# A graph layer with a mixture of experts: node-tile work per group, or in one loop per pass

## The edit

The ticks of a pass are taken in one loop after its six groups, from the count of complete tiles before its first group to the count after its last. In the last pass they stay behind every group, and the work after that is unchanged. The body of a tick is unchanged.

```diff
+        def ticks_of_step(eng, it, tick):
+            before = field(eng, group_code(eng, it * RING), 2)
+            now = field(eng, group_code(eng, it * RING + (RING - 1)), 3)
+            with eng.If(now > before):
+                with eng.Fori(before, now) as t:
+                    t = a_tile(t)
+
+                    def behind(k, stage):
+                        with eng.If(t > k - 1):
+                            stage(nc.s_assert_within(t - k, 0, NT - 1 - k,
+                                                     skip_runtime_bounds_check_because="the branch holds it above zero"))
+                    tick(t, behind)
+
...
                 for q in range(RING):
                     ahead = q + LEAD
                     indices(it + ahead // RING, ahead % RING, first and ahead < RING)
-                    ticks_of_group(act, group_code(act, it * RING + q), tick)
+                ticks_of_step(act, it, tick)
             step(0, True)
             with act.Fori(1, STEPS - 1) as it:
                 step(it, False)
-            it = STEPS - 1
             for q in range(LASTQ):
-                ticks_of_group(act, group_code(act, it * RING + q), tick)
+                ticks_of_group(act, group_code(act, (STEPS - 1) * RING + q), tick)
             last_ticks(act, tick)
...
-                    ticks_of_group(dve, c, tick)
+                    if final:
+                        ticks_of_group(dve, c, tick)
+                if not final:
+                    ticks_of_step(dve, it, tick)
...
-                    ticks_of_group(pe, c, tick)
+                    if final:
+                        ticks_of_group(pe, c, tick)
+                if not final:
+                    ticks_of_step(pe, it, tick)
```

## The computation

```python
deg_out = jnp.clip(segment_sum(ones, src, n), 1.0)
deg_in = jnp.clip(segment_sum(ones, dst, n), 1.0)
h = feats * rsqrt(deg_out)[:, None]
m = segment_sum(h[src], dst, n) * rsqrt(deg_in)[:, None]
x = m @ W_gc + b_gc + (feats @ W_res + b_res)
core = moe_ff(x, Wg, bg, w1, b1, w2, b2)      # top 2 of 64, 256 -> 512 -> 256
y = x + core
out = layernorm(feats + batchnorm(y) * gamma + beta)
```

## Baseline

| | |
|---|---|
| median of 3 runs | 3749.3 us (3738.79 to 3757.83) |
| the profiled execution: own time / span | 3744.76 / 3743.0 us |
| mean granted TensorE clock | 0.757 of full speed |
| busy: TensorE products, weight loads | 2119.7 us (57%), 1747.8 us (47%) |
| busy: GpSimd, VectorE, ScalarE | 2073.9 (55%), 1248.9 (33%), 394.5 us (11%) |
| instructions | 45147 |
| instruction queue q14 | 238 packets, 1.95 MB |

### Profiler output for the unedited kernel

One profiled execution on the slowest core, in us unless ns is written; L12 is line 12 of the kernel. 1 busy time (PEld: TensorE's weight loads), 2 busy tenths in 40 slices (PEclk: granted clock), 3 DMA queues, 4 the chain that ended last, 5 costly groups with the idle time before them and its releaser, 6 DMA issues.

```text
span 3743.0 us, 45147 instructions
## 1 busy us (share of the span) xinstructions
PE 2119.7 (57%) x10214; PEld 1747.8 (47%) x10263; DVE 1248.9 (33%) x3095; ACT 394.5 (11%) x1350; POOL 2073.9 (55%) x2118
## 2 busy tenths in 40 slices
PE   7933434344445455555645554556556788788741
PEld 7922333233334344444434443445444677677631
DVE  9921111112222233323333333334335112222276
ACT  0010000000000000000000000001101222222203
POOL 1056666666666666666656554545551556666632
PEclk6556667677777777777877777778787889899866
DMA  6043333332322222322322222222221445455441
GB/s 234 0 136 87 90 89 90 88 90 84 88 83 79 82 85 85 87 82 82 86 76 85 78 79 69 78 65 75 80 64 40 139 126 168 155 170 156 139 138 69
DMA packets 205309, 362.59 MB, mean 97 GB/s; under 512 B 43336, under 2 KB 126070, under 8 KB 205054
## 3 DMA queue, kind: packets, MB, share of 16 engines
q0 software_dynamic: 93888, 230.63, 21.4%
q1 hardware_dynamic: 104058, 123.31, 10.4%
q10 hardware_dynamic: 7108, 6.43, 0.5%
HBM read 328.57 MB, written 57.52 MB: 103 GB/s over the span
## 4 chain that ended last, share of the span: by engine, by line
issue 28%; another core or an unknown queue 24%; PE 16%; DVE 10%; DVEq 8%; POOL 6%; DMA 2%; POOLq 2%; ACT 1%; ACTq 1%; PEld 0%; PEldq 0%; SPq 0%
PE bank L1173 6%; POOL ring L494 4%; PE bank L1213 3%; PE bank L1153 3%; POOL y L510 2%; DVEq L285 2%; PE bank L1282 1%; PE bank L1288 1%; DVEq L867 1%; DVE slots L875 1%; DVE acc L1066 1%; DVE dstq L859 1%; DMA stage<-y 1%; DVEq L304 1%
## 5 line engine op out<-in xcount | busy, mean ns | idle before, releaser
L467 POOL DMA_INDIRECT ring<-table,ring_idx x792 | 798.8, 1009 | 525.2 <-issue 231.3
L467 POOL DMA_INDIRECT stage<-table,ring_idx x776 | 782.6, 1009 | 479.2 <-issue 263.4
L1173 PE MATMUL bank<-ring,hot 128*128 128x257 f32 x1056 | 275.4, 417 | 199.6 <-DVE hot L861 150.7
L1173 PEld LDWEIGHTS bank<-ring,hot 128*128 128x128 f32 x1056 | 218.6, 212 | 247.7 <-issue 133.3
L971 DVE TENSOR_TENSOR acc<-acc,bank 128x257 f32 x196 | 83.0, 423 | 743.9 <-remote 557.3
L1173 PE MATMUL bank<-stage 128*128 128x257 f32 x1040 | 267.4, 414 | 90.9 <-DVE stage L861 50.6
L1173 PEld LDWEIGHTS bank<-stage 128*128 128x128 f32 x1040 | 213.4, 209 | 136.4 <-DVE stage L861 59.1
L510 POOL DMA_INDIRECT y<-ring,slot_idx x192 | 192.3, 1002 | 115.8 <-issue 95.6
L494 POOL DMA_INDIRECT ring<-nodes,slot_idx x192 | 198.3, 1033 | 96.3 <-issue 71.0
L1282 PEld LDWEIGHTS bank<-ring,stage 128*128 128x128 f32 x1984 | 241.4, 199 | 17.2 <-issue 11.7
L1282 PE MATMUL bank<-ring,stage 128*128 128x128 f32 x1984 | 244.5, 283 | 7.6 <-DVE ring L1023 4.5
(11 more groups left out here) (233 smaller groups left out, 2773.1 us busy)
## 6 DMA issues: line engine op xcount, KB each, us to landing
stage<-in_L_gnn_w_dram SPq DMA_DIRECT2D x128, 512.0 KB
ring<-table,ring_idx POOLq DMA_INDIRECT x792
y<-zeros SPq DMA_DIRECT2D x49, 256.0 KB, 2.3
stage<-y SPq DMA_DIRECT2D x14, 896.0 KB, 7.3
stage<-table,ring_idx POOLq DMA_INDIRECT x776
stage<-in_L_gnn_b_dram SPq DMA_DIRECT2D x64, 128.0 KB
nodes<-yS ACTq DMA_DIRECT2D x49, 128.0 KB
xs<-in_x_dram SPq DMA_DIRECT2D x1, 6144.0 KB
```

What stands on the lines that cost most here:

```text
L467: pool.indirect_dma_start(out=ring(q)[:, j, 0:D], out_offset=None, in_=table[:, :], in_offset=bass.IndirectOffsetOnAxis(ap=ring_idx[:, q, ...
L1173: last = pe.matmul(bank[:, 0:D + 1], hots[:, j, :], ring(q)[:, j, :], start=j == 0, stop=j == CPG - 1)
```

## Forecast, written ahead of the run

The prediction took the gather phase to be bound by GpSimd with about 480 us of stalls from the tile work. From 3749 us it took off 240 and added 30, about 3540 us, with a range of 3340 to 3730.

## On the chip

The kernel now needs 3.3% more time.

The changed kernel takes 3872.0 us (median of 9 runs, 3857.8 to 3889.8) against 3749.5 us (10 runs): a ratio of 1.033, with a 95% interval of 1.031 to 1.036. It is slower.

The account below looks back on a forecast made before the run.

Parts of the forecast that it names:

- GpSimd's stalls bound the phase, about 480 us of them: Gather phase: GpSimd bounds it, stalled 479 us: 208 us for ring slots, 186 and 85 us for indices from ScalarE.
- The "remote" waits are instructions arriving late: Tile work: ScalarE's 239 us idle inside ticks and VectorE's stops of about 10 us were read as late instructions.
- ScalarE writes the next pass's indices before its ticks, so those waits go: Pass end: ScalarE writes all next-pass indices before the ticks, giving GpSimd up to six groups to gather meanwhile.
- About half of the stalls go, 240 us; bunched ticks give back 30 us: Gather phase: 240 of 479 us of GpSimd stalls go; late passes with two or three ticks lose some 30 us.
- The way to slower, 3850 us: code fetched anew for each tick, and nothing overlaps the bunch: Tick loop: refetched code and stopped accumulation, 10 us more for some of 49 tiles, plus ring stalls; chance of slower 0.15.

## Afterwards

### Why the prediction was wrong

The main cause of the 3.3%: long unbroken runs of gathers on GpSimd hold up VectorE's instructions and the completion of TensorE's products, and the change makes these runs longer (83% of the gathers stand in runs of 17 or more, 65% before). With a pause forced after each group's eight gathers the changed kernel falls from 1.033 to 0.991 of the time before, and the kernel before, given the same pause, ends within 0.2% of it (0.989). With seven of eight gathers left out, the changed kernel's gather phase is even 51 us shorter than that of before (1449 against 1500 us).

- **GpSimd's stalls bound the phase, about 480 us of them.** The sizes were right: 1568 gathers at 1.31 us are about 2055 us, and with 509 us of waits for slots and indices that is near the phase of 2618 us. (The stretch from 2050 to 2350 us, to which the prediction gave more than two tiles per pass, has seven ticks, about two in a pass.) But the waits named only who came last, not why VectorE's adds came so late. With seven of eight gathers left out, products and ticks needed some 1500 us, and would fit beside 2055 us of gathers; the gathers slow what they overlap with.
- **The "remote" waits are instructions arriving late.** This step failed. It took waits without a releaser on this core for code that had to be fetched. The change took nearly all instruction traffic out of the phase (21 packets in the run instead of 238, none between 420 and 2960 us), and the "remote" waits of VectorE's add rose from 557 to 806 us; those of ScalarE that the step started from did fall, from 239 to 121 us. VectorE's go when most gathers are left out (one wait of 36 us) or when gathers pause (37 us in all), and with the pause ScalarE's fall to 35 us. With the pause in both, the kernel before moves 238 packets and the changed one 22, and they are 0.2% apart. The Trainium skill, "Runtime: NRT & Kernel Launch", section "Instruction fetch mechanics", says that a taken branch to code that is not at hand forces a DMA fetch and a stall. By that rule fewer copies of the tick would save time; the packet count agrees with it, the time doesn't, since fetches weren't what most of these waits were made of. Whether the 51 us by which the changed kernel leads without most gathers are saved fetches was not isolated.
- **ScalarE writes the next pass's indices before its ticks, so those waits go.** Right: 270 us of index waits fell to none. But the same delay showed up as the next wait in line: slot waits grew from 238 to 625 us, 387 us more.
- **About half of the stalls go, 240 us; bunched ticks give back 30 us.** Both terms failed. The first was below nothing: GpSimd's named waits didn't shrink by 240 us but went from 509 to 625 us, 116 us more, and a tick takes 15.5 us in both kernels. The second, put at 30 us, was the term that counted: it is the 387 us of slot waits. Passes with three ticks grew from 96.7 to 104.4 us, those with two from 83.3 to 87.2 us. During the loop no slot comes free, and GpSimd stops once the ring is full; in the pass of the timelines, three groups were added behind it within some 16 us, three slots came free together, and GpSimd issued 24 gathers with one pause of 1.43 us. A product under that run, which ended at 2115.85 us by its row, could be added only at 2136.65 us, when the run was over. That slots come free one by one with ticks between the groups, and that GpSimd's waits for them are the pauses in which the others catch up, fits the shorter runs of the kernel before but was not tested by itself.
- **The way to slower, 3850 us: code fetched anew for each tick, and nothing overlaps the bunch.** The time was close to the 3872 us measured, for a reason that was half wrong. Code was not fetched anew (21 packets). That accumulation stops during the bunch is true, but it is not the whole cost: with two loops in a pass, each of two ticks at most, the kernel was slower still, at 1.055 of before. The same loop written behind each group, where it has one trip at most, cost nothing (1.000).

The profile had a hint that was passed over: in the kernel before, five VectorE instructions of 0.17 us each took 3.07 us without waiting for any other engine, late in a run of gathers. The Trainium skill, "Perfetto Trace Analysis", section "Summary: the profiler window per engine type", says that the end shown for a TensorE instruction is an estimate. The trace agrees: the product ends at 2115.85 us in the row, and its reader is let go 20.8 us later. Whether the product itself ran longer or its signal came late can't be told from that.

What stays open is what the gathers and the other engines contend for. The runs show that it grows with the length of the run and is nearly gone when GpSimd pauses for 2.8 us, until the gathers have landed, after every eight; they don't show which resource it is. The slowing within a run, at an unchanged 1.31 us from gather to gather, speaks for the length of the run, but it was not tried whether a pause helps that is shorter than the landing, or a lower pace of gathers without pauses. With the pause GpSimd's pace sets the phase in both kernels, so that the 0.2% alone would not show the cause; that the phase got shorter although GpSimd waits more, and the ticks with it, does. All these executions were recorded by the profiler, and whether the recording has a part in the slowing was not tried either. That two loops make the runs longest is read from the trace; no run of that kernel with the pause was made.

### What to carry to other kernels

When work runs under a stream of indirect gathers, look at the time between small instructions of an engine that waits for nobody, and sort it by how long the stream has gone on: if it grows, the stream slows the work. A stream that is broken up by short waits can then be faster as a whole, here by 1.1% in the kernel before (0.7 to 1.6%) and by about 4% in the changed one. Collecting small jobs at the end of a pass made the buffers behind them come free in clumps here, and the producer answered in bursts.

### What the runs showed of the hardware

- After more than about six indirect gathers of 128 rows without a pause (1.31 us from one to the next), VectorE's instructions come farther apart: a stretch of five small VectorE instructions took 0.87 us with none under way, 1.05 us under a run of up to six, 1.89 us of seven to twelve and 3.33 us of more (196 ticks). Where GpSimd paused after every eight gathers, it took 0.91 and 0.95 us (98 ticks).
- A product's completion can reach its reader some 20 us after the end that the profile shows, at the end of the run of gathers. In the changed kernel the mean distance between the two is 1.9 us with pauses (374 us over 196 adds) and 10.8 us without them (2108 us over 196). A part of it is work that VectorE did first: it was idle for 74 us of the 374 us and for 863 us of the 2108 us.
- A wait for the landing of eight gathers takes GpSimd 2.8 us. In the changed kernel its idle time between gathers is 18 us in a pass of six groups with these waits, in place of 22 us on average without them (27 us in a pass with two ticks); in the kernel before it is 18 us either way.
